# The ending of a graph-attention kernel: order of two projections and two contexts on TensorE

**Profiler page.** One profiled execution on the slowest core, in us unless ns is written; L12 is line 12 of the kernel. 1 busy time (PEld: TensorE's weight loads), 2 busy tenths in 40 slices (PEclk: granted clock), 3 DMA queues, 4 the chain that ended last, 5 costly groups with the idle time before them and its releaser, 6 DMA issues.

```text
span 942.7 us, 25390 instructions
## 1 busy us (share of the span) xinstructions
PE 910.1 (97%) x8653; PEld 524.2 (56%) x8653; DVE 817.5 (87%) x1307; ACT 763.0 (81%) x2246; POOL 594.8 (63%) x590
## 2 busy tenths in 40 slices
PE   3989999999999999999999999999999999999977
PEld 1545555555555555555555555555555555555544
DVE  5788889988988988988988988998998998897785
ACT  4687888888888888888888888888888888887782
POOL 5466666666766666666666666666666676664462
PEclk9999999999999999999999999999999999999998
DMA  8558977767867867776776776776776786785576
GB/s 242 124 120 152 177 161 175 184 155 168 186 158 173 178 164 168 176 173 165 178 172 162 181 172 159 178 175 154 177 184 149 176 185 155 174 164 135 116 135 143
DMA packets 372992, 156.08 MB, mean 166 GB/s; under 512 B 322137, under 2 KB 372962, under 8 KB 372962
## 3 DMA queue, kind: packets, MB, share of 16 engines
q1 hardware_dynamic: 372944, 155.69, 71.6%
q10 hardware_dynamic: 18, 0.00, 0.0%
HBM read 54.99 MB, written 25.17 MB: 85 GB/s over the span
## 4 chain that ended last, share of the span: by engine, by line
PE 92%; DVE 4%; ACT 2%; DMA 1%; issue 1%; POOL 0%; SPq 0%; POOLq 0%
PE ps_qk L323 39%; PE ps_m L323 38%; PE ps_m L379 7%; PE ps_s L368 7%; ACT s L578 1%; DMA w_raw_k<-in_L_gnn_Wk 1%; DMA pt<-parts 1%; DVE largest L723 0%; DVE parts L870 0%; DVE s L935 0%; DVE s L823 0%; PE ps_s L323 0%; DVE ct_lo L951 0%; DVE q_lo L807 0%; DVE k_lo L807 0%
## 5 line engine op out<-in xcount | busy, mean ns | idle before, releaser
L1096 POOL TENSOR_TENSOR s<-s,inv_sums 128x768 f32<-128x768 f32 x122 | 179.2, 1469 | 172.5 <-DVE inv_sums L815 172.5
L578 ACT ACTIVATE s<-s,neg_max 128x128 f32<-128x128 f32 x732 | 282.7, 391 | 2.7 <-DVE neg_max L832 2.7
L323 PE MATMUL ps_m<-w_hi_v,ht 128*128 128x384 f16 x762 | 206.3, 326 | 0.0
L1087 POOL TENSOR_TENSOR x_res<-x_res,out_bias 128x768 f32<-128x768 f32 x61 | 110.8, 1817 | 111.8 <-DMA x_res<-in_x 111.8
L323 PE MATMUL ps_qk<-ht,w_hi_q 128*128 128x512 f16 x576 | 174.2, 384 | 3.7 <-DVE w_lo_q L716 3.4
L323 PE MATMUL ps_qk<-ht,w_hi_k 128*128 128x512 f16 x576 | 171.4, 379 | 1.6 <-DVE q_lo L807 1.6
L870 DVE TENSOR_TENSOR parts<-s,parts 128x768 f16<-128x768 f32 x122 | 136.3, 1118 | 10.6 <-ACT parts L600 10.6
L578 ACT ACTIVATION_READ_ACCUMULATOR s<-s,neg_max 128x1 f32 x732 | 139.8, 191 | 0.0
L590 ACT ACTIVATE ct_hi<-ps_m 128x768 f16<-128x768 f32 x59 | 47.8, 810 | 107.1 <-PE ps_m L379 107.1
L823 DVE SCALAR_TENSOR_TENSOR s<-ps_s,unscale,mask 128x768 f32<-128x768 f32 x123 | 124.6, 1013 | 4.3
L323 PE MATMUL ps_m<-w_lo_v,ht 128*128 128x384 f16 x381 | 124.2, 326 | 0.0
(11 more groups left out here) (126 smaller groups left out, 1828.2 us busy)
## 6 DMA issues: line engine op xcount, KB each, us to landing
x_in<-in_x SPq DMA_DIRECT2D x64, 384.0 KB, 3.1
x_res<-in_x SPq DMA_DIRECT2D x64, 384.0 KB, 3.4
out<-y SPq DMA_DIRECT2D x120, 192.0 KB, 2.3
adj_in<-in_adj SPq DMA_DIRECT2D x32, 64.0 KB, 2.7
pt<-parts SPq DMA_TRANSPOSE x128, 4.3
out<-x_res SPq DMA_DIRECT2D x8, 192.0 KB, 1.9
ht<-h_parts SPq DMA_TRANSPOSE x64, 3.7
w_raw_q<-in_L_gnn_Wq SPq DMA_DIRECT2D x1, 576.0 KB, 6.0
```

Of the source, the lines that this page charges most:

```text
L323: last = mm(psum, parts_a[a](i), parts_b[b](i), start=n == 0, stop=n == len(todo) - 1)
L578: last = activation(s[:, b, i, hd, :], s[:, b, i, hd, :], ACT.Exp, bias=neg_max[:, b, i, hd:hd + 1], accum_out=sums[:, b, i, hd:hd + 1])
L1087: nc.gpsimd.tensor_tensor(x_res[:, r, :, :], x_res[:, r, :, :], out_bias[:, :].unsqueeze(1).to_broadcast([128, 2, FEAT]), ALU.add).then_in ...
L1096: nc.gpsimd.tensor_tensor(s[:, b, i, :, :], s[:, b, i, :, :], inv_sums[:, b, i, :].unsqueeze(2).to_broadcast([128, HEADS, NODES]), ALU.mul ...
```

**Starting point.**

- median of 3 runs: 945.0 us (944.23 to 946.23)
- the profiled execution: its own time: 944.66 us
- the profiled execution: its span: 942.7 us
- mean granted TensorE clock: 0.993
- TensorE busy: 910.1 us, 97% of the span
- VectorE busy: 817.5 us, 87%
- ScalarE busy: 763.0 us, 81%
- GpSimd busy: 594.8 us, 63%
- chain that ended last: 92% TensorE, 4% VectorE, 2% ScalarE, 1% DMA

**Task.**

```python
x, adj                       # (128, 128, 384) f32, (128, 128, 128) bool
h = jnp.maximum(_layernorm(x, axis=-1), 0.0)
q = _heads(h @ Wq + bq); k = _heads(h @ Wk + bk); v = _heads(h @ Wv + bv)   # 6 heads of 64
scores = jnp.einsum('bhqd,bhkd->bhqk', q, k) / np.sqrt(HEAD_SIZE)
probs = jax.nn.softmax(scores + jnp.where(adj, 0.0, NEG)[:, None], axis=-1)
ctx = jnp.einsum('bhqk,bhkd->bhqd', probs, v)
out = x + (ctx.transpose(0, 2, 1, 3).reshape(B, S, H) @ Wf + bf)
```

**Modification.** In the ending, TensorE's `context` now takes one graph of a duo at a time. For duos 60, 61 and 62 it is called for both graphs in a row, as before. For duo 63, whose two contexts stood ahead of duo 62's two projections, the order becomes: projection of duo 62 graph 0, context of duo 63 graph 0, projection of duo 62 graph 1, context of duo 63 graph 1. The wait on `ct_lo_ready` 63 and those on `y_ready` go with the projections. The other engines, the DMA queues, the number of instructions and the banks stay as they are.

```diff
--- before.py
+++ after.py
@@ -482,12 +482,11 @@
                     at = (u % 2) * 2 + i
                     score_products(i, u % RING // 2, slice(at * NODES, (at + 1) * NODES))
 
-                def context(u, banks):
-                    for i in range(2):
-                        wait(pe, turned[u % 2][i], 8 * (u - u % 2) + 16)
-                        last = context_products(banks[i], i, u % RING)
-                        if u == 63 or i == 1:
-                            last.then_inc(ct_ps, 1)
+                def context(i, u, to):
+                    wait(pe, turned[u % 2][i], 8 * (u - u % 2) + 16)
+                    last = context_products(to, i, u % RING)
+                    if u == 63 or i == 1:
+                        last.then_inc(ct_ps, 1)
 
                 values_banks = [ps_m[:, i, :] for i in range(2)]
                 first_banks = [ps_s[:, 0, i, :] for i in range(2)]
@@ -504,24 +503,27 @@
                 scores(1, 63)
                 wait(pe, y_ready, 2 * 59 + 1)
                 wait(pe, v_ready, 2 * 63 + 1)
-                context(60, values_banks)
+                for i in range(2):
+                    context(i, 60, values_banks[i])
                 wait(pe, ct_lo_ready, 61)
                 wait(pe, y_ready, 2 * 59 + 2)
                 projection_product(ps_qk[0][:, 0:FEAT], 0, 60 % 2, (proj_ps, 1))
                 wait(pe, v_ready, 2 * 63 + 2)
                 projection_product(ps_qk[1][:, 0:FEAT], 1, 60 % 2, (proj_ps, 1))
                 wait(pe, masked, 2 * 63 + 1)
-                context(61, first_banks)
+                for i in range(2):
+                    context(i, 61, first_banks[i])
                 wait(pe, masked, 2 * 63 + 2)
-                context(62, second_banks)
+                for i in range(2):
+                    context(i, 62, second_banks[i])
                 wait(pe, ct_lo_ready, 62)
                 for i in range(2):
                     projection_product(ps_m[:, i, 0:FEAT], i, 61 % 2, (proj_ps, 1))
-                context(63, first_banks)
                 wait(pe, ct_lo_ready, 63)
                 for i in range(2):
                     wait(pe, y_ready, 2 * 60 + 1 + i)
                     projection_product(ps_qk[i][:, 0:FEAT], i, 62 % 2, (proj_ps, 1))
+                    context(i, 63, first_banks[i])
                 for i in range(2):
                     wait(pe, ct_lo_ready, 64 + i)
                     projection_product(ps_s[:, 1, i, 0:FEAT], i, 63 % 2, (proj_ps, 1))
```

**After the run.** The kernel needs nearly the same time, 0.36% less.

| | before | after |
|---|---|---|
| median (8 runs each) | 945.28 us (944.18 to 946.23) | 942.23 us (940.27 to 942.63) |
| ratio, 95% interval | | 0.9964 (0.9953 to 0.9975) |
| the profiled execution: its own time | 944.66 us | 942.12 us |
| the profiled execution: its span | 942.7 us | 940.2 us |
| TensorE busy | 910.1 us | 907.6 us |

What follows compares the result with a forecast made beforehand. The prediction took the end to be set by TensorE's work after the transposes of duo 63's probabilities land. Idle 1.8 plus clock 1.7, about 3.5 us, with 0.1 allowed for the end, turned 945.0 into 941.6 us, range 940.7 to 943.4.

Steps and rivals of the forecast that it cites:

- The idle term: Ahead of duo 63's contexts: TensorE's idle time, 1.88 us in 928.8 to 932.0, gets filled by projections; about 1.8 us recovered.
- The clock term: Duo 62's projections: with the idle stretch filled the clock stays at 2.4 GHz, 2.94 us instead of 4.68, 1.74 us less.
- The sum: Whole kernel: 1.8 plus 1.7, about 3.5 us gained; with 0.1 us allowed for the end, 945.0 becomes 941.6 us.
- The readiness of the operands: Ending: duo 63's second context runs at about 932.2 without a wait; low halves are ready when their projections come up.
- The end: After the projections: VectorE finishes duo 63's low halves before duo 62's residuals; four residuals and stores bunch up, 0.1 us allowed.
- The slower side: Last four projections: clock falls anyway, half speed throughout, 4.0 us lost against 1.8 recovered, 947.2 us; chance of slower 0.03.

**Why the time fell, and where the prediction was right or wrong.**

**The cause.** In the old order TensorE waited, ahead of the two contexts of the last duo, for the DMA transposes of that duo's probabilities, while the projections of the duo before were ready to run but stood behind the contexts. The change puts them into that wait. From the start of duo 61's projections to the end of the last residual the old order took 14.66 and 14.81 us in two traces, the new one 11.23 and 11.07 us; over the whole kernel the ratio is 0.9964 (0.9953 to 0.9975). With TensorE held in the new order until the second transpose had landed, 1.50 us of idle time came back, the same stretch took 12.73 us, and the kernel took 944.32 us, ratio 0.9987 (0.9978 to 0.9996). In a trace of the new order with a wait for the first transpose in its place, alike up to there, the wait held nothing, TensorE idled nowhere, and the stretch took 11.07 us. So it is the idle time that counts and not the order as such.

**The idle term: right in kind, too small in size.** The prediction took 1.8 us, from one trace in which TensorE was busy 1.32 of 3.20 us. Runs in which the clock did not fall give the term by itself: 944.64 us before against 942.11 us after, 2.5 us. Its size is set by the moment at which the second transpose lands, counted from the start of duo 61's projections: 5.70, 5.88 and 6.34 us in the three traces with the contexts first, and 6.5 and 6.2 us in the two of the changed kernel, where nothing waited for it. In the old order the rest of the tail, up to the end of the last residual, follows that moment, 0.69 + 3.03 + 2.94 + 0.02 + 0.62 = 7.3 us at full clock. In the new order TensorE comes to the second context 6.76 us behind the start (932.53 - 925.77, and 933.16 - 926.40), if the transpose has landed by then, and the tail is 11.07 us. The idle term is then the landing less 3.8 us: 1.9 us in the trace that the prediction read (5.70), and, as an estimate for the two traces of the changed kernel, 2.7 and 2.4 us. The 2.5 us of the medians lie within these. One trace shows one draw of this number.

**The clock term: the step that failed.** The prediction let TensorE lose 1.74 us at the 1.2 GHz level in every run of the old order and get it back in every run of the new one. In the trace of the old order the granted clock was 0.50 from 932.0 to 935.4, behind a stretch in which TensorE was busy 1.32 of 3.20 us. But of 37 runs of the old order only 17 have the lower mean clock (0.991 to 0.993) that such a stretch leaves; they are 1.4 us longer than the other 20 (0.995 or 0.996). Where it falls the price is near the forecast: the 18 matmuls took 4.68 us, and 3.03 us at full clock, 1.65 us less; the prediction had set 2.94 us against them, the time of the next 18. On the average of the runs the term is 17/37 x 1.4 = 0.6 us and not 1.7. That it hangs on TensorE's idle time is shown: with nine spare matmuls in the wait, in the old order, duo 62's projections took 3.03 us, and the mean clock was 0.995 or 0.996 in all 11 runs (944.29 us). Idle time does not bring the fall each time, though: with the 1.50 us of idle time put back into the new order only 2 of 12 runs have 0.993. The Trainium skill (TensorE: Matmul & The Clock Gate, Part 1) says that the clock has two levels, that activity brings it to the higher one, and that the number of matmuls at the lower one differs between runs of one kernel. With the two levels the traces agree (0.50 and 1.00), and the two groups of runs show a difference between runs at the end of this kernel too.

**The sum.** 2.5 + 0.6 = 3.1 us, beside 3.2 us between the medians of the 37 runs of the old order and the 13 of the new one (945.31 and 942.11) and 3.4 predicted. The forecast of 941.6 us was near the measured 942.23 us because two errors, an idle term 0.7 us too small and a clock term 1.1 us too large, nearly cancel.

**The readiness of the operands: right, with little to spare.** The prediction had the second context run without a wait for its transpose. It did, in both traces of the changed kernel, but the transpose had landed only 0.4 and 0.6 us before (at about 933.1 and 932.6, against context starts at 933.48 and 933.16). The low half for duo 62's projections was there in time, and the split of duo 63's first context stayed hidden under duo 62's second projection: no wait stands ahead of duo 63's projections in the new order.

**The end: right.** As the prediction had it, VectorE writes both low halves of the last duo ahead of duo 62's residuals, and four residuals follow close on each other. The last one still began 0.03 us behind the last matmul (937.15 and 937.17), and from its end to the end of the span it took 2.4 us in both orders (942.7 - 940.33 and 940.2 - 937.79). The 0.1 us allowed for it wasn't needed.

**The slower side: did not show.** The prediction gave 947.2 us for a clock that is down over all four projections. (By its own 1.47 us for each they take 11.8 us at half the clock, not its 11.6, which makes it 947.3.) In 13 runs of the new order the mean clock was never under 0.994.

**What stays open.** Why the clock falls in some runs of the old order and not in others was not tried apart: both traces of it are of runs in which it fell, and the share of 17 in 37 is read from mean clocks. Nor is it shown what sets the time of the transposes. In the two traces of kernels with a wait added to the new order, one for the first and one for the second transpose, they took 3.7 to 3.9 us, and in the other six traces 4.8 to 5.5 us. The added waits act only behind the issue of both transposes, but with one or two traces of each kernel it can't be told whether the times go with the run or with the program. It matters: by landing less 3.8 us, a landing at 4.6 us would leave an idle term of only 0.8 us (an estimate).

**What to carry to other kernels.**

Where an engine's instructions run in program order and one of them waits for a DMA, look for work that is already ready and stands behind it; here two projections of nine matmuls each, moved by a few places, gave 3.4 us. Read such a wait in several traces, or from the spread of the times, since its length is set by when the transfer lands and one trace shows one case. And count a clock penalty that follows a short idle time by the share of runs in which it occurs: the mean clock in a run list gives that share without a trace of each run.

**What the runs showed of the hardware that was not expected.**

The clock's reaction to short idle times is not the same in each run of one program: by the mean clock it fell in 17 of 37 runs of the old order and not in the other 20. In the trace of the old order it fell to 0.50 for 3.4 us shortly behind two waits of 1.38 and 0.53 us, with a context between them. In the trace of the new order held until the second transpose had landed it stayed at 1.00 behind a single wait of 1.50 us. The stretches of that trace (from:to, us, busy time of TensorE, its weight loads, VectorE, ScalarE and GpSimd, granted clock, DMA share, GB/s):

```profile
929.00:932.50 3.50, 2.08 (x27) 1.34 (x27) 0.58 (x1) 0.00 (x0) 1.29 (x1) 1.00 0.57 164
932.50:936.00 3.50, 3.50 (x41) 2.09 (x37) 1.14 (x3) 0.98 (x2) 0.00 (x0) 1.00 0.00 0
```

The time of a DMA transpose of the same tile, from issue to landing, differs by a third and more between traces of kernels that do the same work up to there. For duo 63's two transposes, in the trace of the kernel before:

```profile
DMA to landing us min/median/max: 4.8/5.2/5.5
```

and in that of the new order held for the first transpose:

```profile
DMA to landing us min/median/max: 3.7/3.8/3.9
```

And the first weight load took from 7.1 us (last scores at 910.42) to 8.3 us (last scores at 911.71) in traces of kernels that do the same work up to there. A drift of 1.3 us is more than a third of what the change gains, so the spans of two traces are compared from a mark behind it.
